# Two of seven threshold masks per tile pair moved from VectorE to GpSimd, in a two-layer quantise, route and feed-forward kernel

### What does this kernel compute?

```python
gi = jnp.sum(jnp.abs(x)[..., None] <= thresholds, axis=-1)
idx = jnp.minimum(gi, G - 1)
d, zp = deltas[idx], zero_points[idx]
x_quant = jnp.clip(jnp.round(x / d) + zp, 0, N_LEVELS - 1)
x_dequant = (x_quant - zp) * d
q = jnp.where(gi == G, 0, x_dequant)
# then: out0 = x + top-2-of-8 experts(q, gate_w, expert_w)
#       low  = out0 @ weight.T + bias + adapters;  result = out0 + cluster-gated (low @ ffn_weight.T + ffn_bias)
```

### What was edited?

GpSimd makes the masks of groups 3 and 6 of each pair. VectorE leaves these two out and waits for a new semaphore before it uses them. GpSimd's own program, which was a loop of loads and stores, is written out so that the two mask instructions of each pair stand between them; the first waits for the pair's magnitudes and the end of the pair before, the second for the select of group 2, the last one that read its buffer.

```diff
+POOLED = (3, 6)
...
+        pool_mask = sem("pool_mask")
...
+            def masks(p):
+                wide = lambda a: a.rearrange("p b h -> p (b h)")
+                for n, g in enumerate(POOLED):
+                    if n == 0:
+                        pool.wait_ge(scaled, G * p + 1)
+                        if p >= 1:
+                            pool.wait_ge(picked, G * p)
+                    else:
+                        pool.wait_ge(picked, G * p + g - 3)
+                    nc.gpsimd.tensor_scalar(wide(mask[:, g % 4, :, :]), wide(magnitude[p % 2]), by(par2[:, 0, :], g), None,
+                                            ALU.is_gt).then_inc(pool_mask, 1)
+
             load(0)
+            masks(0)
+            masks(1)
             load(1)
             pool.wait_ge(prod_lo, 1)
             pool.dma_start(b_dram[:, 0:2, :], mev[:, :, :]).then_inc(b_store, 16)
             pool.dma_start(b_dram[:, 2, :], mev[:, 0, :]).then_inc(b_store, 16)
             pool.wait_ge(b_store, 32)
             pool.sem_inc(m_free, 2)
-            for j in range(2, KC):
-                load(j)
-                store(j - 2)
-            for j in range(KC - 2, KC):
-                store(j)
+            load(2)
+            masks(2)
+            store(0)
+            load(3)
+            masks(3)
+            store(1)
+            load(4)
+            store(2)
+            masks(4)
+            load(5)
+            store(3)
+            load(6)
+            masks(5)
+            store(4)
+            load(7)
+            store(5)
+            masks(6)
+            store(6)
+            masks(7)
+            store(7)
...
                         dve.wait_ge(picked, G * p + g)
+                        if g in POOLED:
+                            dve.wait_ge(pool_mask, len(POOLED) * p + POOLED.index(g) + 1)
                         last = V.copy_predicated(row, wide(mask[:, g % 4, :, :]), wide(bucket[g]))
...
                     if g + 1 < G:
-                        above(g + 1)
+                        if g + 1 not in POOLED:
+                            above(g + 1)
                         clip(g + 1)
```

### What does the profiler show before the change?

The page is one execution under the profiler, slowest core; times in us unless marked ns, Lnnn a source line. Parts: engine busy times, 40 slices in busy tenths (PEclk is TensorE's granted clock), DMA queues, the critical chain, the costliest instruction groups (busy, mean ns, idle before and its releaser), DMA issues.

```text
span 1072.4 us, 13172 instructions
## 1 busy us (share of the span) xinstructions
PE 904.7 (84%) x4141; PEld 699.4 (65%) x4142; DVE 588.1 (55%) x572; ACT 471.5 (44%) x427; POOL 204.4 (19%) x200
## 2 busy tenths in 40 slices
PE   2498949859633179999999999999993899999997
PEld 2355525535433168788888888888882788877885
DVE  2969899999996899776000002400004345555553
ACT  6968799989993512223222222222224221122220
POOL 0000010100000014343322232333212212222200
PEclk9998969969855579999999999999997899999999
DMA  5613262323063438858222222622218344444410
GB/s 206 149 59 102 80 241 94 109 90 119 21 236 107 167 110 318 297 212 297 78 86 90 98 78 104 205 90 79 98 65 266 110 164 164 164 164 156 147 73 40
DMA packets 50487, 148.42 MB, mean 138 GB/s; under 512 B 15584, under 2 KB 15584, under 8 KB 50272
## 3 DMA queue, kind: packets, MB, share of 16 engines
q1 hardware_dynamic: 32608, 83.26, 22.4%
q0 software_dynamic: 12384, 45.98, 12.5%
q10 hardware_dynamic: 5472, 18.88, 4.4%
HBM read 106.32 MB, written 45.45 MB: 142 GB/s over the span
## 4 chain that ended last, share of the span: by engine, by line
PE 70%; DVE 15%; ACT 7%; issue 4%; DMA 2%; DVEq 1%; POOL 0%; SPq 0%; POOLq 0%; ACTq 0%
PE main L1150 59%; DVE qrow L868 6%; PE psg L1150 3%; PE pst L1272 3%; ACT buckets L663 2%; DVE buckets L854 2%; PE psl L1150 2%; DVE wslots L982 2%; DVE wslots L1007 2%; PE pst L1313 1%; PE pst L1224 1%; ACT buckets L669 1%; ACT gring L669 1%; DMA xa<-in_x 1%; ACT raw L597 1%
## 5 line engine op out<-in xcount | busy, mean ns | idle before, releaser
L1150 PE MATMUL main<-wslots,split 128*128 (+1 forms) x2496 | 587.6, 393 | 1.0 <-DVE wslots L982 1.0
L1150 PEld LDWEIGHTS main<-wslots,split 128*128 128x128 f32 x2496 | 465.3, 189 | 99.7 <-issue 4.5
L709 ACT COPY yout<-main 128x1024 f32<-128x1024 f32 x36 | 36.5, 1014 | 295.5 <-PE main L1150 295.5
L1007 DVE CAST wslots<-stage 128x1024 fp32r<-128x1024 f32 x48 | 42.1, 877 | 177.2 <-PE main L1150 175.1
L1150 PE MATMUL main<-raw,stage 128*128 128x512 f32 x288 | 135.5, 628 | 1.7 <-ACT raw L597 1.7
L535 POOL TENSOR_TENSOR split<-gring,split 128x1024 fp32r<-128x1024 f32 x34 | 83.8, 2464 | 249.3 <-ACT gring L703 249.3
L1150 PEld LDWEIGHTS main<-raw,stage 128*128 128x128 f32 x288 | 57.3, 203 | 70.0 <-issue 67.9
L868 DVE COPY_PREDICATED qrow<-mask,buckets 128x2048 f32<-128x2048 uint8 x40 | 99.5, 2486 | 0.7
L1018 DVE TENSOR_TENSOR wslots<-wslots 128x1088 fp32r<-128x1088 f32 x8 | 9.8, 1286 | 133.6 <-ACT wslots L775 133.6
L663 ACT ACTIVATE buckets<-xa,par 128x2048 int32<-128x2048 f32 x40 | 80.5, 2013 | 0.0
L669 ACT ACTIVATE buckets<-buckets,par 128x2048 f32<-128x2048 int32 x40 | 79.8, 2004 | 0.0
(11 more groups left out here) (193 smaller groups left out, 897.1 us busy)
## 6 DMA issues: line engine op xcount, KB each, us to landing
stage<-in_L_ffn_expert_w SPq DMA_DIRECT2D x48, 512.0 KB, 5.5
y_dram<-yout ACTq DMA_DIRECT2D x36, 512.0 KB, 2.6
xa<-in_x SPq DMA_DIRECT2D x8, 1024.0 KB, 7.0
q_dram<-qrow SPq DMA_DIRECT2D x8, 1024.0 KB, 4.0
raw<-in_L_ffn_expert_w SPq DMA_DIRECT2D x16, 512.0 KB, 6.8
stage<-in_x SPq DMA_DIRECT2D x16, 512.0 KB, 5.2
out<-yout SPq DMA_DIRECT2D x16, 512.0 KB, 2.7
m_dram<-mev POOLq DMA_DIRECT2D x8, 544.0 KB, 3.0
```

The lines of the kernel that those rows point to most:

```text
L709: nc.scalar.copy(yout[:, b, :], main[:, b, :]).then_inc(y_out, 1)
L1007: V.tensor_copy(expart(wslots, odd, 0)[:, c, :], stage[:, c % RING, :]).then_inc(exp_hi, 1)
L1150: return nc.tensor.matmul(o, l, r, start=start, stop=stop)
```

### How fast was the old version?

| | |
|---|---|
| median of three runs | 1071.78 us |
| the profiled execution | 1074.24 us, span 1072.4 us, mean granted clock 0.915 |
| busy time in the span | PE 904.7, DVE 588.1, ACT 471.5, POOL 204.4 us |
| busy tenths, quantiser (about 50 to 340 us) | DVE 9 in most slices, POOL 0 or 1 |
| chain that ended last | PE 70%, DVE 15%, ACT 7% |

### Faster or slower?

The edit cost 4.4% of the run time.

The kernel got slower: 1119.57 us median (1118.12 to 1121.01) against 1071.51 us for the kernel before in the same runs, a ratio of 1.0442 with a 95% interval of 1.0404 to 1.0481. The prediction was 1086 us with a range of 1074 to 1112.

What follows compares the result with a forecast made beforehand. VectorE was taken to bound the quantiser: 13 masks at 0.9 us lose 12 us, some 16 with masks somewhat over 2.4 us, and TensorE's products take up 1 or 2, giving 1086 us, range 1074 to 1112.

Steps and rivals of the forecast that it cites:

- VectorE bounds the stage and a mask saves 1.2 us: Quantiser: VectorE, busy 44.61 of 45 us, sets the pace; a mask takes it 1.30 us, about 1.2 net of overlap.
- VectorE stands still while GpSimd works on SBUF: Quantiser, read from the expert stage: VectorE stands still for about 2.1 us of each GpSimd instruction.
- the selects to stand still too: Quantiser: VectorE's selects read two tensors, so they, like the clips, were taken to stand still during GpSimd's masks.
- the step that took the mask for 2.4 us: GpSimd's mask in the quantiser: reads as many values as a tensor_tensor's two inputs, so 2.4 us, possibly up to 4.
- a mask costs VectorE about 2.1 us and saves 1.2: Quantiser: each mask moved to GpSimd loses VectorE 0.9 us, more if the mask is longer.
- 13 such masks: Quantiser: masks left after pair 0 hides two and pair 1 one; 12 us lost, some 16 with a longer mask.
- that the waits would not bind: Quantiser: group 3's mask has near 10 us, and later GpSimd loads and stores still have a pair of slack.
- pair 0 hides its two masks: Start of the quantiser: pair 0 waits for ScalarE, so its two GpSimd masks cost nothing.
- The rival: Quantiser: a one-input GpSimd mask leaves VectorE alone; about 1.3 us a pair saved, near 1062 us; faster by over 0.5%: 0.13.

### Why the direction was right and the size was wrong

**Main cause.** GpSimd's mask instruction works for 5.45 us, and VectorE's clips and masks can't run in that time. In the kernel with two masks per pair on GpSimd, two VectorE instructions of each pair of tiles take 6.39 us in place of 1.34, a standstill of 5.05 us each, against 1.2 us that a dropped mask saves. A pair takes 45.26 us and not 37.52, and the quantiser ends 46.1 us later, of the 46.6 us by which the span grew. With the same two GpSimd instructions run on the identity tile and an unused output, and all seven masks back on VectorE without any wait for GpSimd, the lengthened instructions were again 6.39 us and the kernel took 1136.73 us, against 1119.57 with the masks moved and 1071 without them. So it is the engines' running at the same time, and neither the data they share nor the wait. Nor is it the order of GpSimd's loads, stores and masks: with that order and every wait kept and its instructions cut to 64 columns, the quantiser ended 6.1 us earlier than in the kernel before.

**Right: VectorE bounds the stage and a mask saves 1.2 us.** With GpSimd's instructions cut to 64 of 2048 columns and every wait and the order kept, no VectorE instruction was long, and the quantiser ended 6.1 us before the original's. The total, 1082.31 us, was higher mainly since the altered masks sent tokens to one more expert tile, 11.8 of the 13.7 us by which the rest of the kernel was longer.

**Right: VectorE stands still while GpSimd works on SBUF.** That was read from the expert stage, where a cast of 0.69 us took 2.88 us beside a GpSimd subtraction, and it carried over. In the expert stage it is still so in the kernel after, where a cast beside a subtraction of 2.40 us is 2.09 us long. The Trainium skill says the same in "SBUF — State Buffer", section "Who interferes with whom": a VectorE instruction in a two-port mode and a GpSimd instruction exclude each other, and the second to come blocks fully. The traces come near to that for 2048 columns (5.05 us still, of an instruction that takes 5.45 us at its shortest) and for 1536 (3.77 of 4.17). With 1024 columns they don't agree with it: VectorE stood still for 0.75 us of 2.86, and there the measurement decides. The prediction took the selects to stand still too, and they didn't: they took 2.45 us on average, and 2.49 before.

**Wrong: the step that took the mask for 2.4 us.** The prediction reasoned that a mask reads 2048 values per partition, as many as the two inputs of a subtraction of 1024 columns that took 2.4 to 2.6 us, and so would take as long, at most 4. The duration goes by columns instead: 4.17 us for 1536 and 5.45 for 2048, 2.7 ns a column, and the subtraction's 2.4 us for 1024 is 2.3 ns a column with two inputs. One input fewer bought nothing. So the term "a mask costs VectorE about 2.1 us and saves 1.2" should have been 5.05 and 1.2, a loss of 3.85 us in place of 0.9. The prediction's 13 such masks would then have given 50 us and a time near 1120. That this comes so close to the measured 1119.57 is partly luck, as the loss was spread over the pairs in another way (see below). The Trainium skill's "GPSIMD Engine Reference", section "4.1 Engine selection", calls a one-input elementwise operation of GpSimd roughly line-rate. No run here bears that out: GpSimd's mask takes 5.45 us at its shortest, and VectorE's of the same size 1.30.

**Partly wrong: that the waits would not bind.** The prediction gave the mask of group 3 three groups of time, near 10 us, and VectorE never waited for that one. The mask of group 6 has three groups of time as well, and there the wait did bind. A GpSimd instruction that comes while VectorE works without a pause can be held up: one mask of group 6 shows 20.75 us, and some 15 of these are waiting. VectorE came to its select first and stood idle for 5.35 us. This happened in two of the eight pairs, 10.7 us in all. It cost about what a standstill of 5.05 us would have, because it took the place of one.

**Wrong in a detail: pair 0 hides its two masks.** The first pair was thought to be held by ScalarE. VectorE was through with it 8.5 us later than before (its next instruction started at 67.41 us and not at 58.87). The second pair gave some 2.5 of it back, and the third lost only 3.2: in the kernel before, VectorE had waited there 8.4 and 4.9 us for ScalarE, which itself waited for TensorE, and now it waited 0 and 2.3 us. The five pairs from the fourth on took 45.1 us each in place of 37.7, 36.9 of the 46.1 us.

**The rival.** The prediction named as the strongest other outcome that a GpSimd mask with one tensor input leaves VectorE alone, with a time near 1062. At 2048 columns that is plainly not so. The saving in it, about 1.3 us a pair, was also too high. ScalarE's 42.13 us of 45 beside VectorE's 44.61 would leave even 2.1 us a pair. With 64 columns and no standstill the five pairs from the fourth on took 37.0 us each in place of 37.7, and the quantiser gained 6.1 us in all, since VectorE then waited for ScalarE, 10.1 us ahead of the clips of the later groups alone.

### What carries over to other kernels?

Before elementwise work goes from VectorE to an idle GpSimd, compare the GpSimd instruction's whole duration with the VectorE time that it saves, however idle GpSimd is; here it was 5.45 us, of which VectorE stood still for 5.05, against 1.2. For shorter instructions this overstates the loss: at 1024 columns VectorE stood still for 0.75 us of 2.86. By these runs a duration is best taken from an instruction with as many output columns, not as many values read. And a VectorE that is busy all the time may be standing still inside its instructions: look for two lengths of the same form, as 1.34 and 6.39 us here, in place of the busy share.

### What was not expected of the hardware?

- The standstill isn't proportional to GpSimd's columns. It was none with 64, 0.75 us with 1024, 3.77 with 1536 and 5.05 with 2048. The same masks in instructions of 1024 columns cost VectorE 0.82 us each, and the kernel took 1085.8 us in place of 1119.57. Still 1.2% over the kernel without them.
- GpSimd can be starved too. A mask of 64 columns takes 0.45 us when nothing is in its way and took up to 15.77 us among VectorE's instructions; one of 2048 columns took up to 20.76 us. The mask that started at 134.54 us ended at 155.29, which is 5.2 us behind the end of VectorE's last instruction before it fell idle (150.08). So it seems to have got nowhere in the 15 us before, though VectorE's selects stood among the clips and masks.
- The standstill fell on clips and masks and not on the selects, whose mean stayed at 2.45 us. Neither a slower rate nor two inputs explains that. Beside a GpSimd mask a small VectorE tensor_tensor with two inputs took 3.54 us, and the same one took 0.23 in the kernel before; in the expert stage one of 1024 columns took 3.30 us in place of 1.23. What sets the selects apart isn't shown. The kernel after, and then the kernel before:

```profile
67.63 5.95 POOL L511 TENSOR_SCALAR mask<-mag,par 128x2048 uint8<-128x2048 f32 x1 [5.30 <-DVE qrow L901]
68.38 3.54 DVE L853 TENSOR_TENSOR biasx<-adpf,sc 128x64 f32<-128x64 f32 x1
```
```profile
59.85 0.23 DVE L822 TENSOR_TENSOR biasx<-adpf,sc 128x64 f32<-128x64 f32 x1
```
